# PSUM banks planned by hand, the residual sum moved behind the second pev, and the decay's bias written into PSUM by ScalarE

**Profiler page.** How to read it: one execution, slowest core, us unless ns; L and a number is a source line. 1 busy time by engine, 2 the same in 40 slices (tenths; PEclk the granted TensorE clock), 3 DMA queues, 4 the chain that set the end, 5 groups by cost and what they waited for, 6 DMA issues and landing times.

```text
span 905.0 us, 17513 instructions; the slowest of 8 cores (896.2 to 905.0 us)
## 1 busy us (share of the span) xinstructions
PE 848.7 (94%) x5867; PEld 446.6 (49%) x5944; DVE 404.7 (45%) x765; ACT 360.6 (40%) x604; POOL 258.1 (29%) x309
## 2 busy tenths in 40 slices
PE   3989789999999999997899899999999999999996
PEld 2636346666666666664344344444444444444442
DVE  5212578888888887776732543000420013200133
ACT  2338345757565656665343110431104411143101
POOL 3336523333333333222200064200432005310041
PEclk9999899999999999999899999999999999999999
DMA  8999988877877776699989932400123002110011
GB/s 258 324 318 302 217 178 210 208 208 188 214 203 206 210 178 180 211 285 249 299 281 309 319 95 93 93 1 1 66 75 93 1 1 93 47 47 1 1 71 46
DMA packets 84162, 144.33 MB, mean 159 GB/s; under 512 B 48458, under 2 KB 48714, under 8 KB 82924
## 3 DMA queue, kind: packets, MB, share of 16 engines
q1 hardware_dynamic: 84012, 143.07, 56.0%
q0 software_dynamic: 64, 0.13, 0.1%
HBM read 98.75 MB, written 33.69 MB: 146 GB/s over the span
## 4 chain that ended last, share of the span: by engine, by line
PE 71%; DMA 16%; DVE 4%; issue 4%; SPq 2%; POOL 1%; ACT 1%; DVEq 0%; POOLq 0%; ACTq 0%
PE pb L773 24%; PE up L741 12%; PE pb L628 9%; PE pb L613 8%; PE op L741 6%; DMA q2i<-q 5%; PE pb L599 5%; PE up L658 2%; DMA wsb<-Wo 2%; DMA xr<-x 2%; DMA w_d<-dqw 2%; DMA wsb<-WxT 2%; DMA wsb<-Wr 2%; DMA wsa<-Wk 1%; PE up L642 1%
## 5 line engine op out<-in xcount | busy, mean ns | idle before, releaser
L773 PE MATMUL pb<-fw,fh 128*128 128x512 bf16 x1003 | 220.9, 379 | 3.4 <-DVE fw L953 2.4
L773 PEld LDWEIGHTS pb<-fw,fh 128*128 128x128 bf16 x1024 | 100.1, 98 | 123.5 <-issue 3.2
L741 PE MATMUL up<-fxn,fw 128*128 128x512 bf16 x651 | 149.5, 379 | 0.7
L1010 DVE SCALAR_TENSOR_TENSOR ft<-pb,ft 128x512 f32<-128x512 f32 x32 | 22.1, 690 | 233.5 <-PE pb L773 229.3
L741 PEld LDWEIGHTS up<-fxn,fw 128*128 128x128 bf16 x664 | 65.0, 98 | 78.3
L1168 ACT ACTIVATE fh<-up,colt 128x512 bf16<-128x512 f32 x83 | 57.0, 687 | 101.9 <-PE up L741 101.9
L1184 ACT ACTIVATE fo<-ft,rs 128x1024 f32<-128x1024 f32 (+1 forms) x17 | 20.1, 1187 | 184.2 <-POOL rs L1300 184.2
L741 PE MATMUL op<-fxn,fw 128*128 128x512 bf16 x322 | 76.8, 379 | 0.3
L1290 POOL TENSOR_SCALAR rs<-mv 128x1 f32<-128x1 f32 x16 | 3.6, 227 | 238.1 <-DVE mv L1020 238.0
L613 PE MATMUL pb<-wM,xn_fm 128*128 128x512 bf16 x241 | 61.4, 388 | 7.8 <-DVE xr L918 5.8
L943 DVE SCALAR_TENSOR_TENSOR dqw<-dqi,sc 128x1024 bf16<-128x1024 int32 x48 | 57.4, 1215 | 15.1 <-DMA w_d<-dqw 15.1
(11 more groups left out here) (109 smaller groups left out, 1087.2 us busy)
## 6 DMA issues: line engine op xcount, KB each, us to landing
dqi<-q SPq DMA_DIRECT2D x58, 512.0 KB, 6.7
w_d<-dqw SPq DMA_DIRECT2D x48, 256.0 KB, 4.3
xr<-x SPq DMA_DIRECT2D x16, 512.0 KB, 5.4
u_d<-xr SPq DMA_DIRECT2D x16, 512.0 KB, 7.6
fw<-w_d SPq DMA_DIRECT2D x4, 2048.0 KB, 13.8
fu<-u_d SPq DMA_DIRECT2D x16, 512.0 KB, 4.3
out<-fo SPq DMA_DIRECT2D x15, 512.0 KB, 2.9
xb<-x SPq DMA_DIRECT2D x14, 512.0 KB, 4.9
```

The source lines that it names most:

```text
L741: ins = e.matmul(bank, fw1[:, c0:c0 + 128], fx[:, 512 * k:512 * (k + 1)], start=(k == 0), stop=(k == KSL - 1), skip_group_check=True)
L773: ins = e.matmul(pb[i % 4], fh[:, 512 * k + 128 * j:512 * k + 128 * (j + 1)], fw2[:, D * k + 512 * hf:D * k + 512 * (hf + 1)], start=(k == ...
L1010: e.scalar_tensor_tensor(out=tl, in0=pb[i % 4], scalar=0.5, op0=ALU.mult, in1=tl, op1=ALU.add).then_inc(s_t, 1)
```

**Old kernel.**

| what | value |
|---|---|
| median of three runs | 909.68 us |
| the profiled execution: its time, its span on core 6 | 906.55 us, 905.0 us |
| TensorE busy (matmul) | 848.7 us, 94% |
| VectorE busy | 404.7 us, 45% |
| ScalarE busy | 360.6 us, 40% |
| GpSimd busy | 258.1 us, 29% |
| TensorE busy from 165 to 225 us (three slots or so) | 59.06 of 60 us |
| TensorE busy from 85 to 105, from 105 to 165 us | 16.88 of 20, 53.28 of 60 us |
| mean granted clock of TensorE from 85 to 105, 165 to 225 us | 0.84, 1.00 |

**Reference program.**

```python
xn = layernorm(layernorm(x))
w  = sigmoid(xn @ Wx @ Ww + bw)           # decay; bw is the bias of this case
k, v, r = xn @ Wk, xn @ Wv, sigmoid(xn @ Wr)
for t in range(2048):                      # per head of 64 channels
    state = (1 - w[t])[:, None] * state + k[t][:, None] * v[t][None, :]
    y[t]  = r[t] @ state
x = x + layernorm(y @ Wo)                  # "the residual sum"
h = layernorm(layernorm(x))
z = silu(h @ dequant(q1, s1) + b1) @ dequant(q2, s2) + b2
out = x + layernorm(h_in + 0.5 * z)        # h_in is the FFN's own normalised input
```

**Change tried.**

1. Banks. Instead of turns of four, a table gives each block its bank: O has banks 0 and 1 to itself in slots 1 to 14, V banks 2 and 3, the first Z block of a slot takes the bank of the state's update (`tb`, now `pb[4]`), the second Z block V's first bank, and K or R banks 3, 2, 3, 2.
2. The bias. Two matmuls in slot 0 spread the bias over all partitions, ScalarE keeps it as `bwb`. From Z block 4 on (28 of 32) ScalarE writes `bwb` into the bank ahead of the block, and the eight matmuls of the block add to it; the ninth is left out.
3. VectorE's order in a slot: the residual sum of the chunk before stands behind the second `pev` instead of between the two halves of `kt`; one dequant takes its place; up to three more stand between the residual sum and the state's update.
4. ScalarE's `x2` of a chunk comes a slot later, between the E pairs, and the last two in the FFN; GpSimd's second `r0` of slot 0 comes before the last casts of Wo, and `ln3` at the end of the slot. The load of the first residual rows goes ahead of the loads of the scales and of the first dequant's rows.

```diff
-BLK_N = {blk: n for n, blk in enumerate(ORDER)}
+BANK = {blk: n % 4 for n, blk in enumerate(PRE + LEAD[0] + [b for pt in FILL[0] for b in pt])}
+for _s in range(1, NCH):
+    BANK.update(zip(LEAD[_s], (0, 1)))
+    BANK.update(zip([b for pt in FILL[_s] for b in pt],
+                    (2, 3, 4, 2, 3, 2, 3, 2) if _s < NCH - 1 else (2, 3, 2, 3, 0, 1)))
+BANK.update({("O", 2 * NCH - 2): 2, ("O", 2 * NCH - 1): 3})
+PREV, _last = {}, {}
+for _b in ORDER:
+    if BANK[_b] < 4:
+        PREV[_b] = _last.get(BANK[_b])
+    _last[BANK[_b]] = _b
...
     def sync_prog(e):
...
         k_transpose(e, 0)
+        e.wait_ge(s_cp, 28)
+        xr_load(e, 0)
         e.wait_ge(d_scl, 32)
...
             if s == 0:
                 e.wait_ge(s_cp, 32)
-            if s >= 3:
-                e.wait_ge(d_u[s % 3], 16 * (s // 3))
-            e.dma_start(out=xr[s % 3][:, :],
-                        in_=x[L * s:L * (s + 1), :]).then_inc(d_xr[s % 3], 16)
-            if s == 0:
-                for t in range(3):
-                    dq_load(e, t)
+                dq_load(e, 0)
+            else:
+                xr_load(e, s)
+            if s == 1:
+                dq_load(e, 1)
+                dq_load(e, 2)
+                x_load(6)
+            if s and s + 6 < NCH:
+                x_load(s + 6)
...
     def tensor_block(e, blk):
         kd, idx = blk
-        n = BLK_N[blk]
-        bank = pb[n % NPB]
-        if n >= NPB:
-            pk, pi = ORDER[n - NPB]
+        bank = pb[BANK[blk]]
+        if kd == "Z" and idx >= 4:
+            e.wait_ge(s_zb, idx - 3)
+        elif PREV[blk]:
+            pk, pi = PREV[blk]
             e.wait_ge(s_free[pk], pi + 1)
...
-                               w[:, D * k + 512 * h:D * k + 512 * (h + 1)], start=(k == 0),
-                               stop=(k == KSL - 1 and kd == "V"), skip_group_check=True)
-            if kd == "Z":
+                               w[:, D * k + 512 * h:D * k + 512 * (h + 1)],
+                               start=(k == 0 and (kd == "V" or idx < 4)),
+                               stop=(k == KSL - 1 and (kd == "V" or idx >= 4)),
+                               skip_group_check=True)
+            if kd == "Z" and idx < 4:
...
     def tensor_sadd(e, c):
         if c:
             e.wait_ge(s_S, c)
+            e.wait_ge(s_sp, 2 * c + 3)
...
     def vector_slot(e, s):
         vector_kt(e, s, 0)
-        if s:
-            vector_u(e, s - 1)
+        if s > 1:
+            dequant()
         vector_kt(e, s, 1)
-        dequant()
         fill(2)
         vector_pe(e, s, 0)
+        if s:
+            fill(3)
         for c in XT[s]:
             vector_xnf(e, c)
-        if s:
-            fill(3)
         fill(4)
         vector_pe(e, s, 1)
         fill(5)
-        dequant(1)
-        dequant(3)
+        if s:
+            vector_u(e, s - 1)
+        dequant(4 if s < 13 else 2)
         if s + 1 < NCH:
             vector_state(e, s)
+        dequant(4)
...
+    def scalar_zb(e, idx):
+        h = idx % 2
+        if idx == 4:
+            e.wait_ge(s_bv, 2)
+        if h:
+            pk, pi = PREV[("Z", idx)]
+            e.wait_ge(s_free[pk], pi + 1)
+        else:
+            e.wait_ge(s_Sa, idx // 2 - 1)
+        e.activation(out=pb[BANK[("Z", idx)]], in_=bwb[:, 512 * h:512 * (h + 1)],
+                     func=AF.Identity).then_inc(s_zb, 1)
+
     def scalar_slot(e, s):
             scalar_E(e, s, sl)
         for blk in LEAD[s]:
             scalar_block(e, blk)
+        if 0 < s < NCH - 1:
+            scalar_zb(e, 2 * s + 2)
+        if s >= 2:
+            scalar_x2(e, s - 2)
         for sl in range(2, 4):
             scalar_E(e, s, sl)
...
         fill(0)
+        if 0 < s < NCH - 1:
+            scalar_zb(e, 2 * s + 3)
         scalar_E(e, s, 4)
         scalar_E(e, s, 5)
         fill(1)
         scalar_E(e, s, 6)
         scalar_E(e, s, 7)
         fill(2)
-        if s:
-            scalar_x2(e, s - 1)
         fill(3)
...
     def gpsimd_prog(e):
             if n == NW0:
                 gpsimd_r0(e, 0, 0)
+                gpsimd_r0(e, 0, 1)
```

More of the change, by code:

```diff
@@ L153, in build @@
     sc2 = sb("sc2", [128, D], BF16)
+    bwb = sb("bwb", [128, D], BF16)
     wbase = at[0]
@@ L239, in build @@
     mbanks = [up[:, 0:512], up[:, 512:1024], op, tb] + pb
+    pb.append(tb)
     f1b = [up[:, 0:512], up[:, 512:1024], op]
@@ L249, in build @@
     s_init, s_bw = sem("s_init"), sem("s_bw")
+    s_bb, s_bv, s_zb = sem("s_bb"), sem("s_bv"), sem("s_zb")
     s_ck, s_cw, s_cp = sem("s_ck"), sem("s_cw"), sem("s_cp")
@@ L370, in sync_prog @@
         for s in range(NCH):
-            if s + 6 < NCH:
-                x_load(s + 6)
             for c in XT[s]:
@@ L407, in sync_prog, with xr_load @@
         sync_ffn(e)
+    def xr_load(e, s):
+        if s >= 3:
+            e.wait_ge(d_u[s % 3], 16 * (s // 3))
+        e.dma_start(out=xr[s % 3][:, :],
+                    in_=x[L * s:L * (s + 1), :]).then_inc(d_xr[s % 3], 16)
     def xn_transpose(e, c):
@@ L467, in sync_ffn @@
         w1_load(e, 3)
-        attn_stores(e, NCH - 2)
         for m in range(NQ2):
@@ L483, in sync_ffn @@
             q2_load(e, m)
+        attn_stores(e, NCH - 2)
         attn_stores(e, NCH - 1)
@@ L574, in tensor_xT @@
         if c == 4:
-            e.wait_ge(s_Mev, 16)
+            e.wait_ge(s_bv, 2)
         if c >= 2:
@@ L704, in fill, with bias @@
                 tensor_block(e, blk)
+        def bias(h):
+            e.matmul((op, tb)[h], ones, bwrow[0:1, 512 * h:512 * (h + 1)], start=True, stop=True,
+                     skip_group_check=True).then_inc(s_bb, 1)
         tensor_E(e, s, 0)
         tensor_E(e, s, 1)
+        if s == 0:
+            bias(0)
         for blk in LEAD[s]:
@@ L711, in tensor_slot @@
         tensor_E(e, s, 3)
+        if s == 0:
+            bias(1)
         fill(0)
@@ L847, in vector_block @@
         kd, idx = blk
-        bank = pb[BLK_N[blk] % NPB]
+        bank = pb[BANK[blk]]
         c, h = idx // 2, idx % 2
@@ L904, in vector_ln2 @@
             e.bn_stats(out=bn2[:, 6 * h:6 * h + 6],
-                       in_=pb[BLK_N[("O", 2 * c + h)] % NPB]).then_inc(s_b2, 1)
+                       in_=pb[BANK[("O", 2 * c + h)]]).then_inc(s_b2, 1)
         e.wait_ge(s_b2, 3 * c + 2)
@@ L918, in vector_u @@
             e.scalar_tensor_tensor(out=xu[:, 512 * h:512 * (h + 1)],
-                                   in0=pb[BLK_N[("O", 2 * c + h)] % NPB], scalar=rs2[c % 2][:, 0:1],
+                                   in0=pb[BANK[("O", 2 * c + h)]], scalar=rs2[c % 2][:, 0:1],
                                    in1=xu[:, 512 * h:512 * (h + 1)], op0=ALU.mult,
@@ L1134, in scalar_slot @@
             scalar_block(e, blk)
+        if 0 < s < NCH - 1:
+            scalar_zb(e, 2 * s + 2)
+        if s >= 2:
+            scalar_x2(e, s - 2)
         for sl in range(2, 4):
             scalar_E(e, s, sl)
+        if s == 0:
+            for h in range(2):
+                e.wait_ge(s_bb, h + 1)
+                e.activation(out=bwb[:, 512 * h:512 * (h + 1)], in_=(op, tb)[h],
+                             func=AF.Identity).then_inc(s_bv, 1)
         fill(0)
+        if 0 < s < NCH - 1:
+            scalar_zb(e, 2 * s + 3)
         scalar_E(e, s, 4)
@@ L1166, in scalar_ffn @@
                 if n == NF + 7 and g == 0:
+                    scalar_x2(e, NCH - 2)
                     scalar_x2(e, NCH - 1)
@@ L1213, in gpsimd_prog @@
             if s:
-                gpsimd_ln3(e, s - 1)
-            gpsimd_r0(e, s, 1)
+                gpsimd_r0(e, s, 1)
             if s + 1 < NCH:
@@ L1223, in gpsimd_prog @@
                                 op=ALU.mult).then_inc(s_Sd, 1)
+            if s:
+                gpsimd_ln3(e, s - 1)
         gpsimd_ln2(e, NCH - 1)
```

**After the run.** New time over old: 0.9962, so close to no change.

The changed kernel takes 906.85 us where the kernel before takes 910.39 us in the same session (medians of 20 runs each). The ratio is 0.9962 (95% interval 0.9951 to 0.9973): about 3.5 us or 0.4% faster, where 14 us were forecast.

What follows compares the result with a forecast made beforehand. TensorE was taken as the bound in the attention slots (over 98% busy, about 165 to 400 us). 8.3 + 12.0 - 4 - 2 = 14 us, so 909.7 - 14 = 895.5 us, range 888 to 904.

Steps and rivals of the forecast that it cites:

- 12.0 us of removed waits: TensorE waits said to go: 5.8 us Z on residual sum, 3.6 us first FFN block, 2.6 us second R half.
- 28 bias matmuls at 0.32 us, less two: 8.3 us: Z blocks: 28 of 32 bias matmuls go, 9.0 us, less 0.6 for two new ones, gives 8.3 us.
- 0.3 us per slot given back by ScalarE's bias write, 4 us in all: Write ahead of two exponentials ends them about 208.5, next E matmul due 208.31; 0.3 us in 14 slots, 4 us.
- The strongest way to be slower: Late dequant DMA delays state, bias write, E matmuls: 2 us in 14 slots, 28 us, near 917; slower 0.06.
- 5.8 us of waits for the residual sum go (4.4 of them in slot 1): Z blocks no longer wait for the residual sum's bank; slot 1's late residual rows are fetched earlier: 5.8 us gained.
- 2.6 us for the second scaled R half of slot 0: Slot 0: wait for that half goes, as GpSimd makes it before the last four Wo casts: 2.6 us gained.
- Slot 15: 3.6 us won, 2 us lost: First FFN block stops waiting for residual sum, 3.6 us; third now waits for second pev and residual sum, about 2.

**Why the prediction was wrong.**

The direction was right; 14 us were forecast and 3.5 came. The main cause of the measured outcome is that the change shortened the first two slots, by 3.9 us on the mean core (52.1 to 48.2 us), and that nothing was left of its largest part, the missing bias matmuls: with these put back alone the ratio to the kernel before is 0.9956 (0.9943 to 0.9969), against 0.9962 with the change as it was.

Two steps of the forecast failed: 12.0 us of removed waits were booked in full, though new waits took the place of most of them, and the time that ScalarE's new writes give back was sized too small. Step by step:

- *28 bias matmuls at 0.32 us, less two: 8.3 us.* The mechanism held: two Z blocks and what follows them take 0.75 us less per slot, 0.37 us for each matmul.
- *0.3 us per slot given back by ScalarE's bias write, 4 us in all.* The mechanism was named rightly and sized too small: the E pair in front of Z came 0.21 us late and Z followed it 0.29 us later than before, 0.5 us in all, because the pair's second matmul also waits for the second exponential. So some 0.25 us of a slot were left (measured: 22.97 to 22.76 us). With that write moved behind the two exponentials alone, an undisturbed slot fell from 22.76 to 22.27 us, and the kernel took 898.34 us against 906.92 before (0.9903).
- *The strongest way to be slower (a dequant waits for its DMA, so the state, the bias write and the exponentials behind it wait) was priced as an all or nothing case of 28 us, and left out of the sum.* It came true in part, in slots 12 and 13, where the stores of the dequantised weights were late: they grew from 46.0 to 47.3 us. Part of that wait is `x2`, which the change put between the bias write and the exponentials (1.13 us); the forecast did not count it, and no run separates it. With fewer dequants ahead of the state in slots 11 and 12, the bias write behind the exponentials and the transposed K of slot 1 ahead of four loads, they took 44.7 us.
- *5.8 us of waits for the residual sum go (4.4 of them in slot 1).* The step that failed here is that a removed wait was booked in full. In slot 1 the wait for late residual rows went, and TensorE waited 3.9 us at the slot's end instead, for the transposed K, which the new order had put behind four loads of 512 KB. With that transfer put first (and one dequant of slot 1 put behind the state's update) the kernel took 901.15 us against 906.92 (0.9938). In the kernel before, the early load of the residual rows alone brought a ratio of 0.9981 (0.996 to 1.0001): there the wait moved to the transposed input and to the first dequant.
- *2.6 us for the second scaled R half of slot 0.* That wait went (2.5 to 0.3 us on the mean core), but the time to slot 1 stayed in these two executions: 101.8 us before, 101.9 after. In the traces TensorE waits 1.41 us for `pev` there, where it had not, and 1.86 instead of 1.31 us for exponentials, and the two new bias matmuls come on top. No run isolates this. In the four other runs with the new order of slot 0 the time to slot 1 was 100.3 to 101.2 us, and 102.0 us in the one with the old order, so up to about 1 us may have been won.
- *Slot 15: 3.6 us won, 2 us lost.* The slot became longer, from 27.4 to 29.0 us. The 2 us came as forecast (2.3 us for the third FFN block on the mean core), but only 2.8 us had been there to win on the mean core, and a dequant between the two halves of `kt` added 1.29 us of waiting. On the profiled core the third FFN block ran for 3.57 us at a granted clock of 0.50, as the first FFN block had in the kernel before (3.48 us at 0.53). All waits of TensorE in the slot together grew from 3.4 to 4.3 us; the rest of the 1.6 us is not explained. This was read from the traces alone.

With ScalarE's write behind the exponentials, slot 1's transposed K ahead of the four loads and fewer dequants ahead of the state in slots 11 and 12, all three together, the kernel took 892.35 us against 906.92, a ratio of 0.985 (0.9823 to 0.9878); the forecast, 895.5 of 909.7 us, is 0.984. That the two agree is in part luck: slots 1 and 2 gave more than was booked for them (52.1 to 44.7 us), an undisturbed slot gave 0.70 us where 0.34 was booked, and slot 15 lost 1.3 us where 1.6 was to be won. What the forecast lacked was the cost of the new order on the engines and queues that were thought to have room.

Three of the new waits also cost more than their length. TensorE of after, around the wait for the transposed K in slot 1 (stretch, its length, busy us and instructions of TensorE, its weight loads, VectorE, ScalarE and GpSimd, granted clock, DMA share, GB/s):

```profile
112.00:121.00 9.00, 9.00 (x140) 6.30 (x137) 6.72 (x16) 6.39 (x11) 2.06 (x2) 1.00 0.97 304
121.00:125.00 4.00, 0.15 (x7) 0.03 (x2) 3.58 (x8) 1.90 (x4) 0.74 (x1) 0.87 0.87 131
125.00:128.00 3.00, 3.00 (x23) 1.53 (x24) 2.76 (x5) 1.60 (x4) 1.68 (x3) 0.50 0.58 147
```

TensorE stood nearly still from 121 to 125 us, and from 125 to 128 us its granted clock was 0.50, that is 1.2 instead of 2.4 GHz; from 131.5 to 135 us, after work without a stop, it was 1.00 again. The O block there took 5.93 us, against 3.62 in an undisturbed slot. The Trainium skill, "TensorE: Matmul & The Clock Gate", section "What's actually happening", says that the throttled state is the default and that activity releases it; the trace agrees. The other two are the waits of 1.82 us in slot 12 (V block 3.29 us instead of 1.89) and of 2.2 us in slot 15. The old wait in slot 1 had cost the same way, which the forecast did not count either; the Z block behind it, in the kernel before:

```profile
115.46 3.56 PE L613 MATMUL pb<-wM,xn_fm 128*128 128x512 bf16 x8 [4.39 <-DVE xr L918]
```

What stays open: in slots 5, 7, 9 and 10 of the changed kernel TensorE stops on some cores for 0.2 to 1.9 us with no releaser in the profile, in slots 9 and 10 in the middle of the 16 matmuls of the state's product. The kernel before has its longest such stops in slot 6 (0.3 to 1.4 us), and so has the kernel with the bias matmuls put back (0.3 to 0.8 us), which shows none in slots 7 to 13. The cause was not looked for. Nor was it separated how much of the gain in slots 1 and 2 comes from the planned banks and how much from VectorE's new order.

**What to carry to other kernels.**

Work that is taken off the bounding engine and given to one with room is free only at the right place in that engine's order: look at which instruction stands right behind the new one, and who waits for it. When a wait is taken away in a stretch where the DMA queues are full, read what would be waited for next (the next transfer due, by its landing time) before booking the whole wait as gain. And do not let a write that depends on a late producer stand, on an engine that runs in order, ahead of work that the bounding engine needs each slot, or else make its producer early: in this kernel that was done with the order of the dequants, and moving the write itself away from the producer was not tried.

**What was not expected of the hardware.**

A bias matmul with one row between two Z blocks costs more than the distance from its start to the next matmul (0.32 us): by the distance between the blocks it is 0.42 us there (2.14 against 1.72 us), and 0.33 us in front of P (2.15 against 1.82 us), where a matmul of the same 512 columns and 128 rows takes 1.72 / 8 = 0.215 us of the stream.
